# Prologue of a four-layer kernel: split first loads, zeros from a constant, wider style products, new orders

## The edit

- `before` and `exp_b1` leave `vec_sb` (144 columns, now 48) for the last stretch of `mat_sb`, so `hidden(0)` and `route(b, 1)` wait for that load.
- The first stretch of `mat_sb` (480 columns) becomes two: 224 columns first, and `ident`, `turned` (256) as the third issue of ScalarE's queue with a semaphore `s_ident` of its own.
- The fillers read a one-element constant by broadcast in place of the tile `idle`; its memset and wait go. Fillers ahead of attention go from 25 (11, 1, 1, 11, 1) to 15 (10, 4, 1).
- `WIDE` goes from 1 to 64: the moving side of the style and embedding products is 128 columns wide, the same two columns repeated.
- The style net moves from between the attention steps into the prologue, on TensorE and ScalarE.
- `biases` on GpSimd becomes three calls, with the weights of expert 0 between the first and the second.
- All five engine lists have new orders. `SHIFTED` is empty and `exps_whole` and `shifted` are called by nobody.

```diff
-WIDE = 1
+WIDE = 64
@@ tables
-    ("before", E * E), ("exp_b1", E * FC))          # end of VEC
+    # both now at the end of MAT
-    ("adapt_w", 128), ("rep_a", A), ("down_w", A), ("down_swap", A), ("ident", 128), ("turned", 128),
+    ("rep_a", A), ("down_w", A), ("down_swap", A), ("adapt_w", 128), ("ident", 128), ("turned", 128),
-        idle = sb("idle", [128, 512], BF16)
+        zero = nc.const_aps.tensor(0.0, (128, 1), F32).bitcast(BF16)[:, 0:1]
@@ early_loads (ScalarE's queue)
-                act.dma_start(mat_sb[:, 0:ADA_AT], mats[:, 0:ADA_AT]).then_inc(s_early, 16)
+                act.dma_start(mat_sb[:, 0:IDENT_AT], mats[:, 0:IDENT_AT]).then_inc(s_early, 16)
                 act.dma_start(sml_sb[:, 0:SML_LATE], smls[:, 0:SML_LATE]).then_inc(s_sml, 16)
+                act.dma_start(mat_sb[:, IDENT_AT:ADA_AT], mats[:, IDENT_AT:ADA_AT]).then_inc(s_ident, 16)
@@ filler
-                    pe.matmul(region, idle[:, 0:128], idle[:, 0:region.shape[-1]], start=True, stop=True)
+                    pe.matmul(region, zero.to_broadcast([128, 128]), zero.to_broadcast([128, region.shape[-1]]), start=True, stop=True)
@@ GpSimd's order
             constants()
+            identity()
+            masked()
             inverse_root(0, 0)
-            masked()
             inverse_root(1, 0)
-            identity()
-            biases()
             inverse_root(0, 1)
+            biases_loaded()
+            inverse_root(1, 1)
+            weights1_low(0)
             weights2_low(0)
-            weights1_low(0)
-            inverse_root(1, 1)
+            biases_split()
+            biases_placed()
@@ ScalarE's order
             tables("silu_and_others")
+            subject_out()
             time_sines()
             time_silu()
+            style_first_out()
+            style_second_out()
             tables("natural_log_exp_and_others")
+            style_third_out()
             queries(0, 0)
-            subject_out()
             queries(0, 1)
+            values(0)
+            style_values()
             queries(0, 2)
             queries(0, 3)
-            values(0)
-            style_first_out()
+            style_exp()
             exps(0)
-            style_second_out()
             exps(1)
             turned_high(0)
-            style_third_out()
             exps(2)
             turned_high(1)
-            style_values()
...
-            style_exp()
             queries(1, 1)
+            values(1)
+            queries(1, 2)
             style_log()
-            queries(1, 2)
-            values(1)
+            queries(1, 3)
+            exps(4)
+            context_turned(0)
             tables("exp_and_others")
-            queries(1, 3)
-            context_turned(0)
-            exps(4)
+            turned_high(4)
             exps(5)
-            turned_high(4)
@@ TensorE's order
-            pe.wait_ge(p_idle, 1)
-            filler(P[3][:, :], 11)
+            filler(P[3][:, :], 10)
             adapter_chosen()
             adapter_bias()
-            filler(P[3][:, :], 1)
             adapter_down(0)
             adapter_up()
             adapter_turn(0)
-            filler(P[3][:, :], 1)
+            adapter_down(1)
             adapter_out(0)
-            adapter_down(1)
-            filler(P[3][:, :], 11)
+            filler(P[3][:, :], 4)
+            subject()
+            masks(0)
+            adapter_turn(1)
+            adapter_out(1)
+            style_first()
             embedding_products()
-            adapter_turn(1)
+            style_second()
+            masks(1)
             turn_normed(0)
-            masks(0)
-            adapter_out(1)
-            subject()
+            style_third()
             filler(P[3][:, :], 1)
             project_k(0)
             project_q(0)
-            masks(1)
-            masks(2)
             project_v(0)
+            style_products()
             scores(0)
-            style_first()
             scores(1)
-            style_second()
+            masks(2)
+            masks(3)
             scores(2)
...
@@ VectorE's order, its beginning: the list now has identities, clamped, chosen_fours and validity ahead of the angles they stood behind,
@@ and time_angle(1) right behind valid_fours; later, values_low, turned_low and gated_sum calls trade places with their neighbours
```

More of the change, by code:

```diff
@@ L62 @@
     ("b_scale", 1), ("b_shift", 1), ("bq", 1), ("bk", 1), ("g2", 1), ("beta2", 1), ("ln_g", 1), ("ln_b", 1),
-    ("hyp_b1", 1), ("hyp_b2", 1), ("sty_b1", 1), ("sty_g", 1), ("sty_b", 1), ("bv", 1), ("head4", HG),
-    ("before", E * E), ("exp_b1", E * FC))
-MAT, NMAT = table(
-    ("adapt_w", 128), ("rep_a", A), ("down_w", A), ("down_swap", A), ("ident", 128), ("turned", 128),
-    ("W_ada", 2 * D), ("gamma_rows", D), ("beta_rows", D), ("Wq", D), ("Wk", D), ("Wv", D),
-    ("Wo", D), ("sty_w1", SH // 2), ("hyp_w2", SH), ("W1", FF), ("W2", FF), ("router_w", E))
-ADA_AT, QKV_AT, STY_AT, LATE = MAT["W_ada"][0], MAT["Wq"][0], MAT["Wo"][0], MAT["W1"][0]
+    ("hyp_b1", 1), ("hyp_b2", 1), ("sty_b1", 1), ("sty_g", 1), ("sty_b", 1), ("bv", 1), ("head4", HG))
+MAT, NMAT = table(
+    ("rep_a", A), ("down_w", A), ("down_swap", A), ("adapt_w", 128), ("ident", 128), ("turned", 128),
+    ("W_ada", 2 * D), ("gamma_rows", D), ("beta_rows", D), ("Wq", D), ("Wk", D), ("Wv", D),
+    ("Wo", D), ("sty_w1", SH // 2), ("hyp_w2", SH), ("W1", FF), ("W2", FF), ("router_w", E),
+    ("before", E * E), ("exp_b1", E * FC))
+IDENT_AT, ADA_AT, QKV_AT, STY_AT, LATE = MAT["ident"][0], MAT["W_ada"][0], MAT["Wq"][0], MAT["Wo"][0], MAT["W1"][0]
 SML, NSML = table(
@@ L228, in ff_bank @@
             return P[2 if b == 0 and part == 1 else 7][:, part * 256:part * 256 + 256]
-        s_vec, s_x, s_early, s_sml, s_ada, s_qkv, s_sty, s_sml_late, s_mask, s_late, s_out = [
-            sem(n) for n in ("s_vec", "s_x", "s_early", "s_sml", "s_ada", "s_qkv", "s_sty", "s_sml_late", "s_mask", "s_late",
+        s_vec, s_x, s_early, s_ident, s_sml, s_ada, s_qkv, s_sty, s_sml_late, s_mask, s_late, s_out = [
+            sem(n) for n in ("s_vec", "s_x", "s_early", "s_ident", "s_sml", "s_ada", "s_qkv", "s_sty", "s_sml_late", "s_mask", "s_late",
                               "s_out")]
@@ L234, in build @@
         s_w = [sem(f"s_w{e}") for e in range(E)]
-        p_idle, p_ones, p_zero, p_zero_t, p_sty0, p_vones, p_half, p_eps, p_bf, p_mask, p_pick = [
-            sem(n) for n in ("p_idle", "p_ones", "p_zero", "p_zero_t", "p_sty0", "p_vones", "p_half", "p_eps", "p_bf", "p_mask", "p_pick")]
+        p_ones, p_zero, p_zero_t, p_sty0, p_vones, p_half, p_eps, p_bf, p_mask, p_pick = [
+            sem(n) for n in ("p_ones", "p_zero", "p_zero_t", "p_sty0", "p_vones", "p_half", "p_eps", "p_bf", "p_mask", "p_pick")]
         p_idf, p_a, p_t, p_idc, p_valid, p_oh4, p_hot_e, p_hots, p_invalid, p_hot_s, p_picked, p_passed = [
@@ L252, in build @@
         s_q, s_k, s_v, s_qT, s_kbd, s_vh, s_vl = [sem(n) for n in ("s_q", "s_k", "s_v", "s_qT", "s_kbd", "s_vh", "s_vl")]
-        s_score, s_max, s_exp, s_pt, s_hi, s_lo = [sem(n) for n in ("s_score", "s_max", "s_exp", "s_pt", "s_hi", "s_lo")]
+        s_score, s_max, s_shift, s_exp, s_pt, s_hi, s_lo = [sem(n) for n in ("s_score", "s_max", "s_shift", "s_exp", "s_pt", "s_hi", "s_lo")]
         s_cx, s_rsum, s_ctxv, s_tc, s_ctxT, s_z2 = [sem(n) for n in ("s_cx", "s_rsum", "s_ctxv", "s_tc", "s_ctxT", "s_z2")]
@@ L266, in build @@
         LOW_ON_DVE = (1, 3, 5, 7, 9, 11, 13, 15)
+        SHIFTED = ()
         def up_to(n, mine):
@@ L356, in inverse_root, with shifted @@
                 pool.tensor_tensor(rstd[:, n, b:b + 1], spread, neghalf[:, :], ALU.pow).then_inc(s_rs[n], 1)
+            def shifted(s):
+                b, g = divmod(s, GROUPS)
+                heads = slice(g * HG, (g + 1) * HG)
+                pool.wait_ge(s_max, s * 2 + 2)
+                pool.tensor_tensor(negs[:, b, heads, :], negs[:, b, heads, :], negmax[:, b, heads].unsqueeze(2).to_broadcast([128, HG, S]),
+                                   ALU.subtract).then_inc(s_shift, 1)
             def weights1_low(e):
@@ L387, in _ @@
             weights2_low(2)
+            style_scales()
+            weights2_low(3)
+            inverse_root(2, 0)
+            weights2_low(4)
             weights1_low(3)
[L389 to L392, removed]
+            weights2_low(5)
             weights1_low(4)
-            weights2_low(5)
             weights1_low(5)
             inverse_root(3, 0)
+            weights1_low(6)
             weights2_low(6)
-            weights1_low(6)
             inverse_root(4, 0)
+            weights1_low(7)
             weights2_low(7)
-            weights1_low(7)
             inverse_root(2, 1)
@@ L494, in exps, with exps_whole @@
                     ins.then_inc(s_exp, 1)
+            def exps_whole(s):
+                b, g = divmod(s, GROUPS)
+                heads = slice(g * HG, (g + 1) * HG)
+                act.wait_ge(s_shift, up_to(s, SHIFTED))
```

(119 more changed lines are left out.)

52 lines of the change are left out of this document (23 added, 29 removed).

## What the kernel has to compute

```python
x = _L0_cond_ref(x, theta, phi)                    # a rotation of pairs by cos/sin of a per-batch angle
# L1: adapter with a chosen expert matrix, residual, layer norm
hidden = gelu(x @ down_W.T + down_b)
hidden = where(valid, hidden @ Wsel.T + bsel, hidden) + domain_emb[idx]
x = _ln(hidden @ up_W.T + up_b + x) * ln_gamma + ln_beta
# L2: norm modulated by a time embedding; attention, 16 heads of 8, a full bias and a mask; gated feed-forward of 512
emb = silu(sin_emb(timestep)); scale, shift = split(emb @ W_ada + b_ada)
h = _ln(x) * (1 + scale) + shift
x = h + softmax(q k^T / sqrt(8) + bias + mask) v @ Wo + bo      # shape of it; h is what attention reads
h = _ln(x) * g2 + beta2
x = x + _gelu2(h @ W1 + b1) @ W2 + b2
# L3: norm, instance norm, gamma/beta from a small "style" net of the subject, mixture of 8 experts
se = subj_emb[subject_ids]
hyp = relu(se @ hyp_w1 + hyp_b1) @ hyp_w2 + hyp_b2
gamma, beta = split(relu(hyp @ sty_w1 + sty_b1) @ sty_w2 + sty_b2); gamma = softplus(gamma) + 1e-8
h = h_norm * gamma + beta
gates, idx = top_k(softmax(h @ router_w), 2)
out = x + sum_e combine[e] * (relu(h @ exp_w1[e] + exp_b1[e]) @ exp_w2[e] + exp_b2[e])
```

## Where the time went without the edit

| | |
|---|---|
| time, median of 3 | 71.22 us (71.14 to 71.40) |
| the profiled execution | 71.38 us, span of its slowest core 69.6 us |
| spans of the 8 cores | 68.4 to 69.6 us, granted clock 1.0 on each |
| TensorE (PE) busy | 64.2 us, 92% |
| VectorE (DVE) | 49.7 us, 71% |
| ScalarE (ACT) | 46.1 us, 66% |
| GpSimd (POOL) | 38.5 us, 55% |
| chain of waits by engine | PE 62%, DVE 13%, ACT 11%, DMA 5%, issue 5% |

### One profiled run, no edit

One profiled execution on the slowest core, in us unless ns is written; L12 is line 12 of the kernel. 1 busy time (PEld: TensorE's weight loads), 2 busy tenths in 40 slices (PEclk: granted clock), 3 DMA queues, 4 the chain that ended last, 5 costly groups with the idle time before them and its releaser, 6 DMA issues.

```text
span 69.6 us, 2081 instructions; the slowest of 8 cores (68.4 to 69.6 us)
## 1 busy us (share of the span) xinstructions
PE 64.2 (92%) x700; PEld 49.9 (72%) x700; DVE 49.7 (71%) x223; ACT 46.1 (66%) x142; POOL 38.5 (55%) x60
## 2 busy tenths in 40 slices
PE   3998999899999899699999999999999999999960
PEld 1334963775568855547896599889799999899950
DVE  5249588893999698559789978466689949508840
ACT  0606238837999979999991227899359899369100
POOL 6200007988999973069979997016835185613200
DMA  0889999999999999800000000000000000100001
GB/s 0 190 173 227 260 307 311 306 348 306 349 314 307 316 339 360 323 12 0 9 0 5 0 0 0 0 9 0 0 14 0 0 0 0 47 0 0 0 0 38
DMA packets 3081, 8.47 MB, mean 122 GB/s; under 512 B 480, under 2 KB 1456, under 8 KB 2816
## 3 DMA queue, kind: packets, MB, share of 16 engines
q1 hardware_dynamic: 2832, 8.02, 37.2%
q10 hardware_dynamic: 240, 0.34, 2.1%
HBM read 8.23 MB, written 0.13 MB: 120 GB/s over the span
## 4 chain that ended last, share of the span: by engine, by line
PE 62%; DVE 13%; ACT 11%; DMA 5%; issue 5%; ACTq 0%; DVEq 0%
PE bank L725 5%; PE bank L895 5%; DMA vec_sb<-in_vecs 5%; PE bank L897 5%; PE bank L896 5%; PE bank L865 5%; PE bank L864 5%; PE bank L866 5%; ACT probs L493 3%; DVE negs L1243 3%; PE bank L612 3%; PE bank L629 2%; DVE pT_low L1252 2%; ACT L422 2%; PE bank L891 2%
## 5 line engine op out<-in xcount | busy, mean ns | idle before, releaser
L533 ACT ACTIVATE hide<-bank,vec_sb 128x128 f32<-128x128 f32 x64 | 17.3, 398 | 5.1 <-PE bank L866 3.7
L372 POOL TENSOR_TENSOR hide_low<-hide 128x512 bf16<-128x512 f32 x8 | 9.3, 1162 | 10.4 <-ACT hide L533 10.4
L612 PE MATMUL bank<-idle 128*128 128x512 bf16 x34 | 11.3, 460 | 1.2 <-DVE idle L1027 1.2
L356 POOL TENSOR_TENSOR rstd<-mv,neghalf 128x1 f32<-128x1 f32 x8 | 4.8, 600 | 12.9 <-DVE mv L1200 12.8
L895 PE MATMUL bank<-w_sb,hide 128*128 128x128 bf16 x64 | 11.7, 219 | 0.0
L897 PE MATMUL bank<-w_sb,hide_low 128*128 128x128 bf16 x64 | 11.7, 219 | 0.0
L896 PE MATMUL bank<-w_low,hide 128*128 128x128 bf16 x64 | 11.6, 217 | 0.0
L865 PE MATMUL bank<-hT,w_low 128*128 128x128 bf16 x60 | 10.7, 218 | 0.0
L864 PE MATMUL bank<-hT,w_sb 128*128 128x128 bf16 x60 | 10.7, 218 | 0.0
L866 PE MATMUL bank<-hT_low,w_sb 128*128 128x128 bf16 x60 | 10.7, 217 | 0.0
L493 ACT ACTIVATE probs<-negs,negmax 128x128 f32<-128x128 f32 x32 | 10.1, 394 | 0.3 <-DVE negmax L1243 0.3
(11 more groups left out here) (207 smaller groups left out, 159.1 us busy)
## 6 DMA issues: line engine op xcount, KB each, us to landing
w_sb<-in_experts SPq DMA_DIRECT2D x8, 512.0 KB, 17.1
bias_sb<-in_bias SPq DMA_DIRECT2D x2, 1024.0 KB, 11.2
mat_sb<-in_mats SPq DMA_DIRECT2D x1, 516.0 KB, 16.2
mat_sb<-in_mats SPq DMA_DIRECT2D x1, 256.0 KB, 5.4
mat_sb<-in_mats ACTq DMA_DIRECT2D x1, 240.0 KB, 3.9
sml_sb<-in_smls SPq DMA_DIRECT2D x1, 203.1 KB, 6.5
mat_sb<-in_mats SPq DMA_DIRECT2D x1, 192.0 KB, 6.0
mat_sb<-in_mats SPq DMA_DIRECT2D x1, 160.0 KB, 6.3
```

Source lines behind the costliest of these rows:

```text
L372: pool.tensor_tensor(hide_low[:, slot, :], hide[:, slot, :], high(hide[:, slot, :]), ALU.subtract).then_inc(s_hl_pool, 1)
L533: ins = act.activation(hide[:, slot, col], up_bank(n)[:, col], ACT.Relu, bias=vec("exp_b1", e * FC + c, 1))
L612: pe.matmul(region, idle[:, 0:128], idle[:, 0:region.shape[-1]], start=True, stop=True)
```

## On the chip

The edit cost 1.8% of the run time.

The changed kernel is slower. Its executions took 72.21 to 73.53 us, median 73.03; those of the kernel before 71.14 to 72.12, median 71.31. The ratio is 1.0176, 95% interval 1.0138 to 1.0214. It rests on the changed kernel's two faster executions (72.21 and 72.75 us, within 1.5% of each other), which average 1.2 us more than the 71.2 us of the kernel before. The two slower ones are not another case: in the order of their times from the fastest, 7, 8, 5 and 6 of the eight cores had a mean clock of 0.976 or less.

The account below looks back on a forecast made before the run. Bounds: first loads at the start, ScalarE with VectorE and TensorE nearly full from 18 to 21 us, TensorE in the expert units. 0.9 - 0.1 + 0.5 - 0.4 + 0.2 = 1.1 us off 71.22 gave 70.1 us, between 69.0 and 71.4.

Parts of the forecast that it names:

- the term for the split load: At the start: waiting for the second half of the first matrices (`ident`, `turned`) may give back 0.1 us.
- the first two terms (0.9 - 0.1): At the start: 0.9 us gained by smaller vector and matrix loads, 0.1 us given back waiting for `ident` and `turned`.
- thin work from 9 to 12 us: Before attention: TensorE, kept busy mostly by fillers, gets gaps with 10 fewer, and its clock may fall to half.
- The clock as the way to the other side: Before attention: half clock for three busy microseconds loses about 1.5 us beyond the gain, giving 71.6 us; slower: 0.16.
- 0.9 us off the start: At the start: two thirds off the vector load and half off the first-needed matrices, estimated to save 0.9 us.
- 0.5 us gained in attention: From 18 to 21 us: moving six style activations frees 1.0 us of ScalarE, half of which should show.
- 0.4 us lost ahead of it: Ahead of the first scores: the style net's products, moved there, cost an estimated 0.4 us.
- the stretch from 18 to 21 us: In attention: ScalarE busy for all 3.00 us, VectorE for 2.93 and TensorE for 2.92.
- Expert units, 0.2 us: In the expert units, where TensorE is full: the same products in another order, 0.2 us gained.
- the sum had said 1.1: Whole kernel: 0.9 - 0.1 + 0.5 - 0.4 + 0.2 = 1.1 us off 71.22.

## Looking back

### Why the prediction was wrong

The prediction was 70.1 us, 1.1 us faster; the changed kernel was 1.8% slower, 72.21 and 72.75 us in the two executions compared, against 71.2.

**Main cause.** The step that failed is the term for the split load: "the wait for the second half (`ident`, `turned`) may give back 0.1 us". Split off and issued third in ScalarE's queue, that half landed at 6.6 to 7.7 us, where the undivided load had landed at 3.8 to 4.6. VectorE, which works in order, stood 0.8 to 1.9 us before it, and TensorE 0.5 to 2.15 us behind VectorE. TensorE's first product of x came at 8.0 us on average of the cores, where it had come at 7.35: 0.65 us later in place of the 0.8 sooner that the first two terms (0.9 - 0.1) promise. Then TensorE's clock fell to half on five of eight cores, on the worst from 8 to past 14 us. That core took 70.5 us, while the ones that kept their clock took 67.6 to 68.2, less than any core in the profile before. By the slowest span, an estimate from the runs puts about 1.0 us on the late matrices and 1.1 us on the lost clock: 69.8 and 70.3 us in the changed kernel, 68.6 to 69.3 with the clock kept up, 68.0 without the wait.

Three comparisons show it. The kernel before with all the changed loads took 75.14 us (ratio 1.0506), and with the narrower vectors alone 70.97 us (ratio 0.9926), with slowest spans of 71.5 to 72.6 and of 68.7 to 70.7 us; the split of the first matrices is what lies between them. In the changed kernel six fillers laid over the wait, which stays, kept the clock up and took 71.60 us, 0.9 us off. And with the load undivided and thirteen fillers at the start in place of ten, the changed kernel took 70.35 us, ratio 0.9861 (0.9798 to 0.9924).

**A second weak place, which the prediction did not have.** It looked for thin work from 9 to 12 us. The fillers that matter are the first: they now start at 0.76 us, are ten in place of eleven and end at 4.8 to 5.2 us. With the undivided load the adapter's products follow only at 5.1 to 6.0 us, and in the profiled execution two cores did not come up to full speed before 13.2 and 13.5 us. With the load undivided and ten fillers three of four executions took 72.34 to 72.68 us, their slowest cores 69.8 to 70.0; the fourth, with no core above 67.5 us, took 70.13 us. So undoing the split alone does not help; undoing both loads took 72.61 us. Thirteen fillers at the start kept the clock on all 32 cores of four executions. In the changed kernel itself no core of the profiled execution lost its start, and its adapter products come sooner, at 4.9 to 5.4 us. They wait for the choosing of the adapter, and that for the vectors, whose 24 KB landed 2.0 to 3.2 us after their issue beside the smaller first matrices, and 2.7 to 3.7 us beside the undivided ones; that this saved the start is argued, not shown, as the idle time ahead of the products does not separate lost starts from good ones. The Trainium skill, in "TensorE: Matmul & The Clock Gate", section "What's actually happening", says that "the default state is throttled, and activity releases the throttle". The traces agree: eight adapter products took 1.94 us where it was not yet released, 1.00 to 1.08 us where it was, and 1.2 to 1.8 us where it was released among them.

**The clock as the way to the other side.** The prediction named it, priced it at 1.5 us beyond the gain and gave it 0.16. The mechanism came, mostly by the wait. It came at the predicted place too, once the wait was gone: with the load undivided and ten fillers one core of the profiled execution ran at 0.50 from 9 to 12 us. Its size was about right: the five slowed cores of the changed kernel start their first scores 0.7 to 2.1 us later than the core that lost nothing and waited least, the difference of their waits taken off. What failed was the chance. Eight cores must all keep the clock, and the gap alone does not settle it: cores with gaps of 0.91 and 0.92 us lost it, others with 0.89 and 0.97 us did not. In that execution the three that kept it are the three whose adapter products had taken longest (1.50 to 1.81 us, the others 1.03 to 1.40), so whose clock had come up last; with the loads alone in the old order two cores with products of 1.00 us kept it as well. What separates them was not found.

**0.9 us off the start.** Right as far as it goes: the choosing of the adapter starts at 4.1 us on average of the cores in place of 5.2, and at 4.3 us with the loads alone in the old order. But this gain comes from the smaller first matrices, and the late half took it back; the fastest kernel has them undivided and starts the choosing at 4.7 us. Whether the late half can be had without its harm was not tried. The narrower vectors alone gave 0.74% (ratio 0.9926, 0.9891 to 0.9960), about 0.5 us.

**Style net: 0.5 us gained in attention, 0.4 us lost ahead of it.** The first was too careful: from the first to the last score product it took 15.5 us before and 14.3 after on the same core, 1.2 us gained. How much of it is the style net's and how much the new orders' was not separated; of the six activations that moved, only two had stood in the stretch from 18 to 21 us that the prediction read as full. The second was about right: in the kernel with one load and thirteen fillers TensorE's first product of x starts at 7.1 us on average, 0.3 sooner than before, and the first scores at the same 14.9 us, so 0.3 us are lost between them.

**Expert units, 0.2 us.** From the first expert's low products to the last sum's start it was 26.3 us before and 25.9 after on the same core: 0.4 us.

With one load and thirteen fillers the slowest span is 1.4 us shorter than before, and the sum had said 1.1. That they lie so close is luck: the kernel measured has not the split that the 0.9 stood for, and the 1.2 us of attention, forecast as 0.5, stand in its place.

**Outside the sum altogether: 0.6 us behind the span.** The changed kernel's time is 2.4 to 2.9 us above its slowest span, the kernel before's 1.74 to 1.84. A 16 KB block of instructions is fetched there on every core of the changed kernel and on none before. The Trainium skill, in "Runtime: NRT & Kernel Launch", section "Instruction fetch mechanics", says that instructions are refilled in 16 KiB blocks and that a taken branch to a target outside the fetched ones forces a fetch; the size of 16,384 bytes agrees, and whether it is such a branch no run here shows. The narrow vector load, one more semaphore and a TensorE program of about the old length were each tried and do not explain it; what does stays open. That the fetch costs the time is inferred from where it lies, from runs in which both vary together, and from one core: with the narrower vectors alone a single core made such a fetch inside its span and took 3.40 us from its last output transfer to its end, the other seven 1.92 to 2.06.

### What to carry to other kernels

Splitting a load makes its first part early and its last part late; before splitting, find the first instruction that needs the last part, and what stands behind it in that engine's list without needing it. TensorE's waits in a prologue can be paid twice, once as waits and again as half speed afterwards (here about 1.0 and 1.1 us), so cover them with products of zeros until the real work flows, at the start above all, and judge by the slowest of the cores and not by the mean. The cover has its price, too: without a lost clock the cores took 66.4 to 67.5 us with ten fillers and 66.7 to 68.1 us with thirteen. And compare time with span in each kernel: when they drift apart, look behind the last instruction.

### What the runs showed of the hardware

- A mean granted clock of 1.000 does not say that a core ran at full speed. Core 1 of the kernel with one load took 1.94 us for eight products that took others 1.08, with its clock listed as 1.000; only the length of the products shows a start that never came up.
- Gaps of nearly the same length end differently: 0.97 us of idle TensorE cost one core nothing and 0.91 us cost another half its speed, in the same execution. Behind six products of zeros even 1.61 us cost nothing; behind seven, 2.30 us did.
- Products of zeros read from a one-element constant by broadcast hold the clock like those of a real tile: thirteen of them at the start, with one load, and six over the wait each kept all cores at 0.997 or more; with seven over the wait some cores fell to 0.976 to 0.982 in two of ten executions.
- What is issued beside a small load changes when it lands: over the profiled executions of all kernels here, 24 KB of vectors took 1.9 to 3.2 us beside first matrices of 112 KB and 2.4 to 3.7 us beside 240 KB. The 128 KB issued third took 5.0 to 7.4 us, where all 240 KB in one took 2.7 to 4.0.
- With equal slowest spans (67.9 to 68.1 us) a kernel's time varied from 69.81 to 70.62 us.
